# A two-layer field-interaction network: another order of the first layer's work and of the partitions it is held in

**Profile.** One profiled execution on the slowest core, in us unless ns is written; L12 is line 12 of the kernel. 1 busy time (PEld: TensorE's weight loads), 2 busy tenths in 40 slices (PEclk: granted clock), 3 DMA queues, 4 the chain that ended last, 5 costly groups with the idle time before them and its releaser, 6 DMA issues.

```text
span 352.1 us, 4981 instructions; the slowest of 8 cores (337.9 to 352.1 us)
## 1 busy us (share of the span) xinstructions
PE 327.4 (93%) x1312; PEld 236.7 (67%) x1312; DVE 287.6 (82%) x758; ACT 238.8 (68%) x843; POOL 188.0 (53%) x204
## 2 busy tenths in 40 slices
PE   8787959988799999999999999999999999999997
PEld 3364737766466767766776677667776777777755
DVE  4463878998878988898889888988899789999952
ACT  1341465767637868878877787797798679888920
POOL 6825343775535597569756976698615641111110
PEclk9998798999879999999999999999999999999978
DMA  7604021302312440132013201320011000000000
GB/s 201 205 14 71 13 53 42 69 4 54 79 33 33 114 148 13 22 77 67 2 21 61 80 7 13 57 80 18 2 54 74 32 2 0 0 1 3 0 0 0
DMA packets 13291, 15.99 MB, mean 45 GB/s; under 512 B 3490, under 2 KB 8606, under 8 KB 13263
## 3 DMA queue, kind: packets, MB, share of 16 engines
q1 hardware_dynamic: 10383, 14.99, 13.0%
q0 software_dynamic: 2880, 0.69, 5.1%
HBM read 14.40 MB, written 1.26 MB: 44 GB/s over the span
## 4 chain that ended last, share of the span: by engine, by line
PE 50%; DMA 14%; POOL 12%; DVE 10%; ACT 6%; issue 6%; SPq 2%; DVEq 0%
PE ps L842 12%; PE ps L846 11%; PE ps L843 10%; PE ps L761 9%; DMA fac<-fields 8%; POOL pair L436 6%; ACT ps L548 5%; DMA emb<-table,rows 4%; DVE lanes L659 4%; POOL emb L418 4%; DVE lanes L647 4%; PE ps L793 1%; PE ps L783 1%; POOL lanes L449 1%; PE ps L743 1%
## 5 line engine op out<-in xcount | busy, mean ns | idle before, releaser
L548 ACT ACTIVATE ps<-ps,x 128x128 f32<-128x128 f32 x760 | 208.8, 367 | 81.0 <-PE ps L846 76.4
L842 PE MATMUL ps<-w2h,x1h 128*128 128x512 f32 (+1 forms) x320 | 148.8, 465 | 4.8 <-DVE lanes L659 1.8
L659 DVE TENSOR_TENSOR lanes<-ps,lanes 128x512 f32<-128x512 f32 x190 | 130.1, 685 | 17.3 <-ACT ps L548 13.0
L846 PE MATMUL ps<-w2h,x1l 128*128 128x512 f32 (+1 forms) x320 | 124.9, 390 | 0.8 <-DVE x1l L596 0.8
L843 PE MATMUL ps<-w2l,x1h 128*128 128x512 f32 (+1 forms) x320 | 124.7, 390 | 0.0
L418 POOL DMA_INDIRECT emb<-table,rows x90 | 93.0, 1033 | 45.3 <-PE ps L846 26.5
L647 DVE SCALAR_TENSOR_TENSOR lanes<-ps,x,lanes 128x128 f32<-128x128 f32 x360 | 101.3, 343 | 11.2 <-PE ps L846 7.4
L842 PEld LDWEIGHTS ps<-w2h,x1h 128*128 128x128 f32 x320 | 61.1, 191 | 35.4 <-issue 14.8
L843 PEld LDWEIGHTS ps<-w2l,x1h 128*128 128x128 f32 x320 | 61.1, 191 | 16.1 <-issue 8.1
L449 POOL TENSOR_TENSOR lanes<-lanes 128x256 f32<-128x256 f32 x31 | 22.8, 734 | 89.9 <-DVE lanes L659 89.9
L846 PEld LDWEIGHTS ps<-w2h,x1l 128*128 128x128 f32 x320 | 60.8, 190 | 13.8 <-DVE x1l L596 1.1
(11 more groups left out here) (57 smaller groups left out, 125.2 us busy)
## 6 DMA issues: line engine op xcount, KB each, us to landing
fac<-fields SPq DMA_DIRECT2D x30, 234.0 KB
w2f<-w SPq DMA_DIRECT2D x4, 512.0 KB, 11.5
fac<-fields SPq DMA_DIRECT2D x15, 117.0 KB
emb<-table,rows POOLq DMA_INDIRECT x90
fields<-emb SPq DMA_DIRECT2D x18, 53.6 KB
wt1s<-wt SPq DMA_DIRECT2D x1, 512.0 KB
wt2s<-wt SPq DMA_DIRECT2D x1, 512.0 KB
w2f<-w SPq DMA_DIRECT2D x1, 448.0 KB
```

The costliest lines, as they stand in the source:

```text
L548: act.activation(lane, lane, ACT.Copy, scale=x0[:, t, m:m + 1]).then_inc(scaled, 1)
L659: dve.tensor_tensor(own, bank(s), own, ALU.add).then_inc(added, 1)
L842: pe.matmul(dst, hi, w2h[:, w], start=True, stop=False)
L846: pe.matmul(dst, lo, w2h[:, w], start=False, stop=True).then_inc(bank_full, 1)
```

**Old kernel.**

| what | value |
|---|---|
| measured, median of 3 executions | 353.57 us (349.9 to 372.05) |
| profiled execution | 353.94 us |
| its span, slowest core (core 7), granted clock | 352.1 us, 0.966 |
| its fastest core (core 3), granted clock | 337.9 us, 1.000 |
| TensorE, VectorE, ScalarE, GpSimd busy | 93%, 82%, 68%, 53% of the span |
| turning x0 (line 743), a matmul, its weight load | 32 of each, 229 ns, 138 ns (medians) |
| summing x2 (line 770), a float32 matmul in two passes, weight load of one pass | 64 passes, 256 ns, 188 ns (medians) |

**Reference program.**

```python
e = stack([tbl_f[ids[:, f]] for f in range(39)], axis=1)        # [2048, 39, 16] float32

def cin_layer(x0, xk, W, b):
    return relu(einsum('bhd,bmd,shm->bsd', xk, x0, W) + b[None, :, None])

x1 = cin_layer(e, e, W1, b1)       # 128 features from every pair of the 39 fields
x2 = cin_layer(e, x1, W2, b2)      # 128 features from every pair (x1 feature, field)
z = concatenate([x1.sum(-1), x2.sum(-1)], -1)                   # [2048, 256]
h = relu(concatenate([z, dense_ctx], 1) @ W_top1 + b_top1)      # 512
h = relu(h @ W_top2 + b_top2)                                   # 256
y = h @ W_top3                                                  # [2048, 1]
```

**Change tried.** The slots of the first layer's seven contractions move, for chunks 6 to 9, from 9 to 30 to a spread from four slots ahead of the chunk to slot 29; their products are made by GpSimd one tile earlier; and the gathers are paced otherwise. For chunk 1, products and contractions move one slot later. On the 117 partitions the field becomes the outer and the shift the inner index, in the loads, in the selection matrices of chunk 0 and in the host's layout of W1; x0 is no longer turned by a transpose of 39 partitions but by a float32 matmul over all 117, with every third column of the identity.

```diff
-NEXT_MULTIPLY_AT = [0] * KT
-NEXT_AT = [5] * KT
+NEXT_MULTIPLY_AT = [1] * KT
+NEXT_AT = [6] * KT
...
 def order_of(q):
-    return FIRST_ORDER if q < FIRST else SPLIT_ORDER
+    return FIRST_ORDER if q < FIRST else SPLIT_ORDER if q == FIRST else SPREAD_ORDER
+SPREAD_ORDER, SPREAD_AT = [0, 2, 1, 3, 5, 4, 6], [-4, 2, 8, 13, 18, 24, 29]
+SPREAD_HIGH_AT = [4, 17]
+SPREAD_PAIRS_IN = [[0, 1, 2], [3], [4, 5], [6]]
...
-        for i, some in enumerate(PAIRS_IN):
+        ahead, lists = (0, PAIRS_IN) if q + 1 == FIRST else (1, SPREAD_PAIRS_IN)
+        for i, some in enumerate(lists):
             for e in some:
-                plan("pool_multiply", TILE0[q] + i, (q + 1, e))
+                plan("pool_multiply", TILE0[q] + i - ahead, (q + 1, e))
     if q + 1 >= WHOLE:
-        for e, k in zip(HALVES, HIGH_AT):
+        for e, k in zip(HALVES, HIGH_AT if q + 1 == FIRST else SPREAD_HIGH_AT):
...
-    ats = NEXT_AT if q == 0 else [at(k) for k in (FIRST_AT if q + 1 < FIRST else SPLIT_AT)]
+    ats = NEXT_AT if q == 0 else [at(k) for k in (FIRST_AT if q + 1 < FIRST else SPLIT_AT if q + 1 == FIRST else SPREAD_AT)]
...
-    turn = at(TURN_X0_AT) if q > 0 else 4
+    turn = at(TURN_X0_AT) if q > 0 else 5
...
-PER_PERIOD = [4] + [5] * 7 + [2, 2, 2, 5] * 6
+PER_PERIOD = [4] + [5] * 7 + [4, 3, 2, 2] * 6
...
-                shifted = bass.AP(fields.tensor, start, [[STEP[g] * LONG, PER], [LONG, M], [1, cols(q)]])
+                shifted = bass.AP(fields.tensor, start, [[LONG, M], [STEP[g] * LONG, PER], [1, cols(q)]])
                 sp.dma_start(fac[:, q % 2, g, 0:cols(q)], shifted).then_inc(fac_in[q % 2][g], 16)
...
-                    turned = bass.AP(turned.tensor, turned.offset, [turned.ap[0], turned.ap[1], [STEP[g], PER], [1, M]])
-                    dve.tensor_copy(pick[:, g, :, :].rearrange("p j (k m) -> p j k m", m=M), turned).then_inc(pick_set, 1)
+                    turned = bass.AP(turned.tensor, turned.offset, [turned.ap[0], turned.ap[1], [1, M], [STEP[g], PER]])
+                    dve.tensor_copy(pick[:, g, :, :].rearrange("p j (m k) -> p j m k", k=PER), turned).then_inc(pick_set, 1)
...
-                    mm = pe.transpose(ps[:, Z2, X0_AT + i * M:X0_AT + (i + 1) * M], fac[0:M, q % 2, 0, i * P:(i + 1) * P], ident[0:M, 0:M])
+                    mm = pe.matmul(ps[:, Z2, X0_AT + i * M:X0_AT + (i + 1) * M], fac[:, q % 2, 0, i * P:(i + 1) * P],
+                                   ident[0:KR, 0:KR:PER], start=True, stop=True)
...
-    k, i = np.divmod(np.arange(KR), M)
+    i, k = np.divmod(np.arange(KR), PER)
```

**Predicted.** TensorE was taken to bound the kernel; 5 us of waits, 6 of clock and 2 of small waits, less likely 3 for extra passes, were put at net 10 to 12 us off 353.57: 342 us, range 335 to 350.

**After the run.** Change in run time: +4.0%.

The changed kernel takes 365.87 us (median of 4 runs, 363.77 to 367.96). It is 1.0402 times as long as the kernel before, with a 95% interval of 1.0243 to 1.056: slower by 4%.

A forecast was written before the change was run, and what follows sets the result against it.

The forecast's parts named there:

- The loads of the fields: Shifted field loads, 5.53 us to land: 3 outermost keeps work on few DMA engines, 39 spreads it; landing in some 2 us.
- Shorter waits: TensorE's four waits for VectorE's late products, 35 to 107 us: about 3 us saved in the first, 2 us in others.
- the clock: Granted clock, down to 0.84 in two stretches between 35 and 107 us, should hold with shorter waits: 7.5 us, 6 counted.
- the turning of x0: Cost on TensorE: 32 more passes for the fields' columns, 188 ns per weight load, at most 6 us, likely 3.
- The spread slots: After 107 us, the spread passes were to remove 2 us of small waits.
- The step that failed: From 107 us on TensorE is busy 36.78 of 38 us, so nothing that shortens another engine's work helps there.
- The way to the other side: Clock still falls on one core, contractions four slots ahead wait for the first layer's bank, passes cost 6 us: 356 us.

**Why the prediction was wrong.**

**Main cause of the slowdown.** The change repaced GpSimd's gathers from 2, 2, 2, 5 to 4, 3, 2, 2 in each group of four tiles. In a group's first tile they stand ahead of the products and the low half (the rest that is left when a product is split for TensorE) that TensorE needs next; four of them take 4.94 us. On the slowest core TensorE stood 13.5 us in three waits for the low half and 3.1 us in one for a product, much as on the other seven, and had a granted clock of 0.91 to 0.96 from 107 to 258 us. With the gathers put behind the low half in that tile, and nothing else altered, the time fell from 365.87 to 345.19 us; with the new pacing alone put into the kernel before, it rose from 350.7 to 364.42 us. The place of the gathers is thus shown from both sides. Going back to the old pacing in the changed kernel is no cure: it took 373.29 us, as the earlier products then waited for their loads.

**The loads of the fields: right.** The prediction took it that an access pattern with 3 outermost keeps a load on few DMA engines, and that 39 outermost spreads it. Here are stretches of the two traces in which a chunk's five loads run (2 us each; the last figures are granted clock, DMA share and GB/s), first of the kernel before:

```profile
190.00:192.00 2.00, 1.91 (x9) 1.33 (x9) 1.90 (x5) 1.37 (x5) 0.22 (x1) 1.00 0.44 81
196.00:198.00 2.00, 1.87 (x8) 0.91 (x6) 2.00 (x6) 1.71 (x7) 1.58 (x2) 1.00 0.25 81
```

and of the kernel after:

```profile
178.00:180.00 2.00, 2.00 (x10) 1.67 (x10) 1.77 (x6) 1.33 (x5) 1.70 (x2) 1.00 0.74 231
180.00:182.00 2.00, 2.00 (x10) 1.48 (x9) 2.00 (x8) 1.51 (x6) 0.03 (x1) 1.00 0.80 264
```

The same loads run at 231 to 264 GB/s instead of about 80, and at a DMA share of 0.74 to 0.80; before, it was 0.20 to 0.46 in the stretches from 188 to 200 us. With the order of partitions alone changed, such a stretch had 259 GB/s at 0.82. The Trainium skill, DMA: Bandwidth & Descriptors, section "Why a DMA increments its semaphore by 16 and not by 1", says that the number of engines is the largest, up to 16, that divides the slowest dimension of both sides; by that rule it is 3 for outermost dimensions of 3 and 117, and 13 for 39 and 117; an estimate from it is a share of 0.19 before and 0.81 after. The traces agree closely after the change and roughly before. The prediction saw its agreement in shares of 0.15 to 0.25 between 35 and 107 us. These decide nothing: they are means over 22 to 25 us, with loads and without, and the changed kernel has 0.19 to 0.24 there.

**What the loads were worth: nearly as much as forecast, but not by the parts of the sum.** Shorter waits were reckoned at 5 us, the clock at 6, against some 3 us for the turning of x0: 8 us. With the order of partitions alone the kernel took 344.41 us against 350.7: 6.3 us less, ratio 0.9835 (0.9752 to 0.9917, which is 3 to 9 us). The waits for VectorE's products fell by 3.9 us on the slowest cores, from 8.0 to 4.1, and by 2.5 us in the mean of all eight. The mean granted clock of all cores, in the runs timed together, rose from 0.980 to 0.991, by an estimate 3.8 us of 345. By these figures both terms were too large. They were read from one core, the one with the lowest clock of its execution, 0.966, where the seven others had 0.980 to 1.000.

**Turning x0: near, by an estimate.** It was put at 3 us likely. In the changed kernel's chain a four-tile chunk's turning takes 0.83 us; before, four transposes held the next matmul back by 0.37 us (209.23 to 209.60 in TensorE's timeline). Six chunks of four tiles at 0.46 and four of two tiles at half of that make 3.7 us. No run has it alone.

**The spread slots: no gain shown.** They were to remove 2 us of small waits after 107 us. The kernel with the new slots and the gathers put behind took 345.19 us, the one with the order of partitions alone 344.41. But these two differ in pacing and in the place of the gathers too, and the intervals of about 1% are wider than 2 us, so a gain of that size is neither shown nor excluded. The waits for a free bank behind VectorE came to 5.4 us from 107 us on with the spread slots and 1.1 us without. What is shown is the cost of the slots with the old pacing: added to the kernel with the new order of partitions they took it from 344.41 to 373.29 us.

**The step that failed: the sum had no term for GpSimd.** The prediction said that from 107 us on nothing that shortens another engine's work would help, and passed from there to pricing nothing that delays it. But TensorE takes the products in order, so GpSimd's queue ends on its path. The trace of before showed that there was no margin (total, times, longest):

```profile
PE ps L761 <- POOL pair L436: 1.5, 3, 0.5
```

TensorE already waited for GpSimd's products, with two gathers ahead of them. Two more at 1.3 us, in four chunks, is 10.4 us; measured with the pacing alone, that wait went from 1.5 to 11.9 us. In the changed kernel the first split product moved from slot 14 to slot 8 besides, so that its low half, with four gathers and a product ahead of it, came up to 4.6 us late.

**The way to the other side was the wrong one.** The prediction's case for a slower kernel, 356 us, rested on the PSUM bank of x1, which contractions begun four slots ahead would wait for; no trace shows such a wait. It also had the clock fall on one core of eight. Instead the clock fell on all eight, behind the new waits: from 107 to 260 us each of them had 0.93 or 0.94. On the slowest core the loss, 0.04 of 38, 0.05 of 37, 0.09 of 38 and 0.04 of 38 us, is 8.3 us, on top of the 16.6 us of waits. The same sum for the slowest core of the kernel with the gathers put behind gives 1.5 us of clock and 2.8 us of waits: 20.6 us less in all. These two cores' spans are 24.8 us apart, 365.7 and 340.9. Another 4.2 us of that is clock from 20 to 35 us, 0.72 against 1.00, ahead of the waits for GpSimd. These are estimates; that the first sum meets the 20.7 us between the medians so closely is chance.

**What to carry to other kernels.**

Before pricing a change, list what each in-order engine issues ahead of the instruction that the bottleneck waits for, and move the work with the latest deadline (here the gathers, wanted a chunk later) behind it. A piece moved earlier for one engine is only earlier if its input and everything queued ahead of it on its maker move too; here the old pacing with the new slots was the slowest of all, 373.29 us. Read a term of the sum from all cores and not from the slowest alone, whose clock may be the worst of its execution. And a load whose outermost dimension is 3 can be worth turning round: here that gave 1.7% (0.8 to 2.5%), with the layout of W1, the selection matrices and the turning of x0 changed to fit.

**What the runs showed of the hardware.**

- Issuing one load of the 117 partitions held SyncE for 0.71 us in the median and 3.19 us at most with the shift outermost, and for 0.79 and 0.94 us with the field outermost (smallest, median and largest duration in ns, first of before, then of after):

```profile
L374 SPq DMA_DIRECT2D fac<-fields x45: 685/714/3189, 24.7 to 261.8; - x45
```
```profile
L381 SPq DMA_DIRECT2D fac<-fields x45: 782/787/937, 24.3 to 264.9; - x45
```

  So issuing a spread load costs 0.07 us more in the median, and the long holds of the issuer, up to 3.19 us, are gone.
- An indirect gather took 1.00 us of GpSimd, and four in a row 4.94 us, 1.3 us from one to the next.
- Waits of 4.5 to 4.6 us on TensorE were each followed by a stretch at the lower level of the clock (0.63 us for a matmul that else takes 0.39). In the changed kernel 8.3 us of lost clock stood beside 16.6 us of waits for GpSimd, these three and one of 3.1 us.
